# Attention stage of a language-model kernel: token turning moved to the front of a slot, output low parts and sums one slot later, u copies ahead of the products

## The chip, the cores and the metric

The kernel runs on one core of a Trainium2 chip. Its engines each run their own instruction queue in order and meet only at semaphores: TensorE (PE), VectorE (DVE), ScalarE (ACT), GpSimd (POOL) and SyncE (SP). The metric is the device time of one execution in microseconds (us), lower is better.

## The reference

32 sequences of 128 tokens, 256 channels, go through a tower of four state-space and MLP layers, then through the attention stage below, then through a mixture of experts. Only the attention stage is changed. `h` is the tower's output.

```
x = layernorm(h)
q = silu(conv(x @ Wq.T)); k = silu(conv(x @ Wk.T)); v = silu(conv(x @ Wv.T))   # causal, 4 taps
beta = sigmoid(x @ Wb.T); mix = sigmoid(x @ Wmix.T)
q, k = l2norm(q), l2norm(k)                      # 4 heads of 64
A = (I + tril(beta * k @ k.T, -1)) ** -1         # per head and chunk of 32 tokens
u, w = A @ (beta * v), A @ (beta * k)
for each of the 4 chunks:                        # a state S is carried along
    u_new = u_i - w_i @ S
    o_i = q_i @ S + tril(q_i @ k_i.T) @ u_new
    S = S + k_i.T @ u_new
o = mix * o + (1 - mix) * v
o = o * rsqrt(mean(o * o) + eps) * norm_w        # per head
h = h + o @ Wo.T
```

## The kernel before

The attention stage is `attention` (L665). Its 32 sequences lie in SBUF as `x`; four of them are a group `m` (eight groups), and two groups are a batch `b` (four batches), since the 32 x 32 systems of two groups are solved together on VectorE. The chunks are run without a carried state: `u` of the chunks so far is multiplied with the masked products of all of them.

The work is laid out in slots. Each engine runs the same loop `for s in range(FIRST, LAST)` and, in each slot, a fixed list of steps; a step runs in the slots that `group_at(s, rel)` or `batch_at(s, rel)` gives for its number `rel`. A batch starts every SPAN = 18 slots, its second group HALF = 6 slots after its first. A slot has no barrier: it is only a place in each engine's queue, and its length is what the waits make of it. Of one batch that starts at slot 0 (slots of the second group are 6 higher, of its outputs 4 higher):

- Slots -5 and -4: `stats_of` (DVE, L1062 and L1070) for two layernorms, `tower_norm` between them (L1076, L1079), and on POOL `rstd_of` and `shift_of` (L788 to L802), the last of which writes `nmr`.
- Slot -3: `normed` (ACT, L916) writes the normalised tokens `hn`, `turn_tokens` (PE, L1340) transposes them into the PSUM banks X, and `tokens_high` (ACT, L925) copies them out as the high part of `a_w`. Slot -2: `tokens_low` (DVE, L1084) writes the low part.
- Slots -1 to 4: six `projection` steps (PE, L1349), each followed by `first_tap` (ACT, L931), three taps on DVE (`taps`, L1094), `gate_out` and `square` (ACT, L943 and L949) and `sums` (PE, L1369).
- Slots 4 and 5: `products` (PE, L1387), copied out by `g_out` (ACT, L971) and `kq_out` (DVE, L1106). Slot 6: `turn_v` (PE, L1398) and `v_scaled` (DVE, L1117), which waits for `inv` of `scales` (POOL, L816 to L835, slot 5).
- Slots 12 to 17: the solution of the systems, all on DVE: `system`, `rows_of`, `pairs_of`, `left_of`, `corner_of`, `turned` (L1124 to L1193). The last writes `tt`.
- Slots 18 to 21 for the first group, 22 to 25 for the second: per chunk `earlier` (PE, L1410, u times g), `residual` (DVE, L1206), `solved` (PE, L1429 and L1431) and `u_out` (ACT, L988, copies u out of PSUM; the next `earlier` waits for it).
- Slots 22 and 26: `outputs` (PE, L1441) and `mixed` (DVE, L1215). Then `add_v` (L1222) and `out_squares` (ACT, L993) at 23 and 27, `sum_squares` (DVE, L1227) and `out_rstd` (POOL, L854, L857) at 24 and 28, `scaled` (L1232) at 25 and 29, `turn_out` (PE, L1451), `out_high` (ACT, L998) and `out_low` (DVE, L1236) at 26, 27, 30, 31, and `out_product` (PE, L1462) with `add_out` (DVE, L1241, adds into `x`) at 28, 29, 32, 33.

So while one batch is projected (slots 0 to 11 of its own), the batch before it is multiplied out, and in slots 12 to 17 DVE solves while PE has little to do. Tokens of a first group are turned in slots -3, 15, 33 and 51, those of a second group in slots 3, 21, 39 and 57.

Of the kernel before, what the change touches and what calls it, by code (L numbers as in the profile page):

```python
# [664 lines left out]
def attention(nc, sems, x, ident, half, lnf_sb, wqkv, wbm, wo, conv, norm_w):  # L665
# [10 lines left out]
    NC = P // C  # L676
    NCH = 3 * NH2
    NB = NG // 2
    ORDER = (2, 3, 0, 1, 4, 5)
    SPAN, HALF = 18, 6  # L680
    FIRST, LAST = -5, SPAN * NB + 16

    def group_at(s, rel):

        b, o = divmod(s - rel, SPAN)
        return 2 * b + o // HALF if 0 <= b < NB and o in (0, HALF) else None
# [6 lines left out]
    with ExitStack() as ctx:  # L693
# [215 lines left out]
        def _(act):  # L909
# [96 lines left out]

            for s in range(FIRST, LAST):
                for i in range(2):
                    m = group_at(s, 4 + i)
                    if m is not None:  # L1010
                        g_out(m, 2 * i)
                for p in range(NCH):
                    m = group_at(s, p)
                    if m is not None:
                        gate_out(m, p)
                        if p < 4:
                            square(m, p)
                m = group_at(s, -3)
                if m is not None:
                    normed(m)  # L1020
                    tokens_high(m)
                for p in range(NCH):
# [4 lines left out]
                if m is not None:  # L1027
                    gates(m)
                m = group_at(s, 4)
                if m is not None:  # L1030
# [6 lines left out]
                if m is not None:  # L1037
                    diagonal(m)
                for gi in range(2):
                    b = batch_at(s, SPAN + 5 + 4 * gi)  # L1040
                    if b is not None:
                        out_squares(2 * b + gi)
                    for h in range(2):
                        b = batch_at(s, SPAN + 8 + 4 * gi + h)
                        if b is not None:
                            out_high(2 * b + gi, h)
                for k in range(2 * NC):
                    b = batch_at(s, SPAN + k)
                    if b is not None:
                        u_out(2 * b + k // NC, k % NC)  # L1050


        @block.vector
        def _(dve):
# [194 lines left out]
            for s in range(FIRST, LAST):  # L1249
# [4 lines left out]
                for gi in range(2):  # L1254
                    b = batch_at(s, SPAN + 4 + 4 * gi)
                    if b is not None:
                        mixed(2 * b + gi)
                m = group_at(s, -2)
                if m is not None:
                    tokens_low(m)  # L1260
                for i in range(2):
                    m = group_at(s, 4 + i)
                    if m is not None:
                        kq_out(m, 2 * i)
# [20 lines left out]
                if m is not None:  # L1285
                    v_scaled(m)
                for gi in range(2):
                    for h in range(2):
                        b = batch_at(s, SPAN + 8 + 4 * gi + h)
                        if b is not None:  # L1290
                            out_low(2 * b + gi, h)
                    for j in range(2):
                        b = batch_at(s, SPAN + 10 + 4 * gi + j)
                        if b is not None:
                            add_out(2 * b + gi, j)
                b = batch_at(s, 12)
# [31 lines left out]
        def _(pe):  # L1328
# [136 lines left out]
            for s in range(FIRST, LAST):  # L1465
# [7 lines left out]
                for k in range(2 * NC):  # L1473
                    b = batch_at(s, SPAN + k)
                    if b is not None and k % NC:
                        earlier(2 * b + k // NC, k % NC)
                for i in range(2):
                    m = group_at(s, 4 + i)
                    if m is not None:
                        products(m, 2 * i)  # L1480
                for p in range(NCH):
                    m = group_at(s, p - 1)
                    if m is not None:
                        projection(m, p)
                m = group_at(s, -3)
                if m is not None:
                    turn_tokens(m)
                for p in range(4):
# [704 lines left out]
```

## Time and profile before

| what | value |
|---|---|
| median of 3 runs | 2051.89 us (2051.57 to 2054.41) |
| the profiled execution, its own time | 2051.84 us |
| its span, first to last instruction | 2050.0 us |
| attention stage in it | about 1040 to 1751 us |
| PE busy over the span | 1604.8 us (78%) |
| DVE busy over the span | 1269.2 us (62%) |
| ACT busy | 865.4 us (42%) |
| POOL busy | 571.2 us (28%) |

The profile is one execution, with start and duration of each instruction, merged into rows where alike ones follow each other. In square brackets a row shows the idle time of its engine just before it and what ended it. Busy PE is at one of two clocks, 1.2 or 2.4 GHz: the same 32 matmuls of a `solved` step take 3.62 or 1.97 us.

### The profile page before, as it was taken

To read this page: it belongs to the slowest core of one execution; us is meant where nothing else is said; L and a number is where in the kernel's file an instruction comes from. 1 tells how busy PE (TensorE), PEld (TensorE's weight loads), DVE (VectorE), ACT (ScalarE), POOL (GpSimd) and SP (SyncE) were. 2 spreads that over 40 slices of the span, in tenths; PEclk is the share of its full clock that TensorE was granted. 3 is DMA by queue.
4 is the path that set the end of the run, shared out by engine and by line. 5 is a ranking of instruction groups with operands and counts; after the bars stand their busy time and mean duration, and the time that the engine had idled before them with its cause. 6 is when DMAs were issued, how large, how long until landed. Compare 5 with 4: busy or idle time off the path is not lost. (4 is left out here: it accounts for less than half of the span.)

```text
span 2050.0 us, 34035 instructions
## 1 busy us (share of the span) xinstructions
PE 1604.8 (78%) x11108; PEld 1438.1 (70%) x11108; DVE 1269.2 (62%) x2834; ACT 865.4 (42%) x1508; POOL 571.2 (28%) x635
## 2 busy tenths in 40 slices
PE   2699999999999999999957378368548737545991
PEld 2598898898889888889845277357447637545990
DVE  4466676666766667666445855684774674564775
ACT  2255556545655555555434223223313402433550
POOL 5422213222322222222121212211302301574551
PEclk9799999999999999999977568667857957557996
DMA  5200001000010000000000000000000000535558
GB/s 132 73 1 0 0 11 42 0 0 0 11 42 0 0 0 1 1 0 0 1 22 1 0 1 1 1 1 1 1 0 1 1 1 1 169 110 143 157 150 269
DMA packets 54934, 68.97 MB, mean 34 GB/s; under 512 B 10240, under 2 KB 47872, under 8 KB 54816
## 3 DMA queue, kind: packets, MB, share of 16 engines
q1 hardware_dynamic: 45216, 43.25, 7.0%
q0 software_dynamic: 8448, 23.15, 3.7%
q8 instruction: 67, 1.10, 0.2%
q10 hardware_dynamic: 1152, 1.06, 0.2%
q14 instruction: 51, 0.42, 0.1%
HBM read 42.05 MB, written 25.38 MB: 33 GB/s over the span
## 5 line engine op out<-in xcount | busy, mean ns | idle before, releaser
L599 PEld LDWEIGHTS ACC<-w_w,g_w 128*128 128x128 f32 x3072 | 389.3, 188 | 46.1 <-DVE g_w L457 19.0
L599 PE MATMUL ACC<-w_w,g_w 128*128 128x256 f32 x3072 | 405.4, 282 | 16.1 <-DVE g_w L457 15.7
L585 PE MATMUL MID<-h,w_w 128*128 128x512 f32 x1536 | 404.8, 398 | 11.1 <-DVE h L386 11.1
L311 ACT ACTIVATE g_w<-MID,col 128x512 fp32r<-128x512 f32 x256 | 176.4, 689 | 386.8 <-PE MID L585 379.8
L457 DVE TENSOR_TENSOR g_w<-gfull,g_w 128x512 fp32r<-128x512 f32 x256 | 179.7, 702 | 240.1 <-ACT gfull L312 239.9
L585 PEld LDWEIGHTS MID<-h,w_w 128*128 128x128 f32 x1536 | 270.9, 189 | 59.5 <-DVE h L386 11.9
L192 POOL TENSOR_SCALAR veps<-mv 128x4 f32<-128x4 f32 x64 | 25.4, 397 | 664.0 <-DVE mv L374 664.0
L312 ACT ACTIVATE gfull<-MID,col 128x512 f32<-128x512 f32 x256 | 174.5, 682 | 0.0
L206 POOL TENSOR_TENSOR x<-x,b_bc (+2 forms) x128 | 132.5, 1064 | 55.1 <-DVE hn L380 55.1
L386 DVE TENSOR_TENSOR h<-full,h 128x512 fp32r<-128x512 f32 x128 | 101.4, 792 | 54.7 <-ACT full L262 51.8
L1349 PE MATMUL bk<-a_w,qkv_w 128*128 128x512 f32 x288 | 100.8, 498 | 30.0 <-DVE a_w L1084 25.1
L261 ACT ACTIVATE h<-TR,col 128x512 fp32r<-128x512 f32 x128 | 100.0, 781 | 54.7 <-PE TR L545 45.0
L1094 DVE SCALAR_TENSOR_TENSOR cv<-bk,cw,cv 128x508 f32<-128x508 f32 x144 | 106.4, 739 | 21.1 <-ACT cv L931 17.5
L567 PE MATMUL UY<-d_w,h 128*128 128x256 f32 x768 | 114.9, 286 | 0.0
L380 DVE TENSOR_SCALAR hn<-x,mv,rstd 128x256 f32 (+1 forms) x256 | 88.6, 409 | 35.2 <-POOL rstd L194 35.2
L567 PEld LDWEIGHTS UY<-d_w,h 128*128 128x128 f32 x768 | 103.3, 195 | 0.0
L1349 PEld LDWEIGHTS bk<-a_w,qkv_w 128*128 128x128 f32 x288 | 64.4, 239 | 53.3 <-DVE a_w L1084 24.4
L262 ACT ACTIVATE full<-TR,col 128x512 f32<-128x512 f32 x128 | 100.3, 783 | 0.0
L1340 PE MATMUL bk<-ident,hn 128*128 128x128 f32 x64 | 15.4, 422 | 107.7 <-ACT hn L916 107.7
L1742 POOL DMA_INDIRECT slot_out<-y,dest_i x80 | 76.8, 960 | 73.9 <-ACT y L1813 61.1
L545 PE MATMUL TR<-ident,hn 128*128 128x128 f32 x512 | 68.1, 277 | 33.8 <-DVE hn L380 33.8
L368 DVE BATCH_NORM_STATS2 stats<-x 128x6 f32 (+1 forms) x256 | 89.7, 413 | 6.1 <-DVE x L452 5.1
(241 smaller groups left out, 2919.0 us busy)
## 6 DMA issues: line engine op xcount, KB each, us to landing
xs<-slots SPq DMA_DIRECT2D x80, 129.0 KB, 2.2
st_w<-w SPq DMA_DIRECT2D x8, 1024.0 KB, 8.0
ys<-slot_out SPq DMA_DIRECT2D x16, 512.0 KB, 6.7
gu_w<-wgu SPq DMA_DIRECT2D x16, 256.0 KB, 4.1
out<-x SPq DMA_DIRECT2D x8, 512.0 KB, 7.4
dn_w<-wd SPq DMA_DIRECT2D x16, 128.0 KB, 4.4
slot_out<-y,dest_i POOLq DMA_INDIRECT x80, 2.6
slots<-pad SPq DMA_DIRECT2D x9, 129.0 KB
```

Source lines behind the costliest of these rows:

```text
L206: pool.tensor_tensor(xx, xx, b2_l, ALU.add).then_inc(b2_done, 1)
L261: act.activation(dst[:, HI, h, :], TR[h][:], ACT.Identity, scale=sc, bias=bi).then_inc(evac_done, 1)
L262: act.activation(full[:, h, :], TR[h][:], ACT.Identity, scale=sc, bias=bi).then_inc(evac_done, 1)
L311: act.activation(g_w[:, m, HI, :], MID[m][:], ACT.Gelu, bias=column(l, 8 + f)).then_inc(gelu_done, 1)
L312: act.activation(gfull[:, m, :], MID[m][:], ACT.Gelu, bias=column(l, 8 + f)).then_inc(gelu_done, 1)
L386: dve.tensor_tensor(dst[:, LO, h, :], full[:, h, :], dst[:, HI, h, :].bitcast(F32), ALU.subtract)\
L457: dve.tensor_tensor(g_w[:, m, LO, :], gfull[:, m, :], g_w[:, m, HI, :].bitcast(F32), ALU.subtract)\
L567: last_mm = pe.matmul(o, h1[:, a, h, tok], d_w[:, b, h, :], start=False, stop=(i == 5))
L585: last = pe.matmul(MID[m][:], w1_w[:, a, h, fs], h2[par][:, b, h, :], start=(i == 0), stop=(i == 5))
L599: last = pe.matmul(o, g_w[:, m, a, tok], w2_w[:, b, f, :], start=(f == 0 and i == 0 and t % 2 == 0), stop=(f == NF - 1 and i == 2), skip_g ...
L1094: dve.scalar_tensor_tensor(dst[:, :, k:P], src[:, :, 0:P - k], cw[:, c, 3 - k:4 - k], dst[:, :, k:P], ALU.mult, ALU.add)\
L1349: last = pe.matmul(CONV[p % 2][:], qkv_w[:, a, h, c * P:(c + 1) * P], a_w[m % 2][:, b, h, :], start=(i == 0), stop=(i == 5))
```

## The change

No instruction is added, removed or altered: steps change their place in the engines' lists. On ACT `normed` goes to the end of slot -4, `tokens_high` to the front of slot -3, and `u_out` from the end of a slot to just behind the gates. On PE `turn_tokens` goes to the front of slot -3, ahead of products and projection. On DVE `tokens_low` goes from slot -2 to -3, and `out_low` and `add_out` go from behind `v_scaled` in their slot to the front of the next slot. The loop is one slot longer.

```diff
-    FIRST, LAST = -5, SPAN * NB + 16
+    FIRST, LAST = -5, SPAN * NB + 17
...
             for s in range(FIRST, LAST):            # ACT
+                m = group_at(s, -3)
+                if m is not None:
+                    tokens_high(m)
                 for i in range(2):
                     m = group_at(s, 4 + i)
...
-                m = group_at(s, -3)
-                if m is not None:
-                    normed(m)
-                    tokens_high(m)
...
+                for k in range(2 * NC):
+                    b = batch_at(s, SPAN + k)
+                    if b is not None:
+                        u_out(2 * b + k // NC, k % NC)
                 m = group_at(s, 4)
                 if m is not None:
                     sums_out(m)
...
+                m = group_at(s, -4)
+                if m is not None:
+                    normed(m)
...
-                m = group_at(s, -2)                 # DVE
+                m = group_at(s, -3)
                 if m is not None:
                     tokens_low(m)
+                for gi in range(2):
+                    for h in range(2):
+                        b = batch_at(s, SPAN + 9 + 4 * gi + h)
+                        if b is not None:
+                            out_low(2 * b + gi, h)
+                    for j in range(2):
+                        b = batch_at(s, SPAN + 11 + 4 * gi + j)
+                        if b is not None:
+                            add_out(2 * b + gi, j)
...
-                        b = batch_at(s, SPAN + 8 + 4 * gi + h)
-                        if b is not None:
-                            out_low(2 * b + gi, h)
...
+                m = group_at(s, -3)                 # PE, behind earlier
+                if m is not None:
+                    turn_tokens(m)
                 for i in range(2):
                     m = group_at(s, 4 + i)
```

The first place is PE in slot 39 (and 21 and 57 alike), where a batch is multiplied out and the next one's second group of tokens is turned: `turn_tokens` is L1340, the projection L1349, `solved` L1431, `outputs` L1441. Before:

```order
L1410 MATMUL bk<-u,g 32x64 x16
L1349 MATMUL bk<-a_w,qkv_w 128x512 x6
L1340 MATMUL bk<-ident,hn 128x128 x8
L1369 MATMUL bk<-heads,sq 128x2 x4
L1431 MATMUL bk<-r,tt 32x64 x16
L1441 MATMUL bk<-u,kq 128x64 x16
```

and in the changed kernel, where every line number is 2 higher:

```order
L1412 MATMUL bk<-u,g 32x64 x16
L1342 MATMUL bk<-ident,hn 128x128 x8
L1351 MATMUL bk<-a_w,qkv_w 128x512 x6
L1371 MATMUL bk<-heads,sq 128x2 x4
L1433 MATMUL bk<-r,tt 32x64 x16
L1443 MATMUL bk<-u,kq 128x64 x16
```

The tokens are turned ahead of the projection instead of behind it.

The second place is DVE in the same slots: the statistics of slot 38, the taps and residual of slot 39, then `mixed` of slot 40. Before:

```order
L1062 BN_STATS stats<-x 128x6 x4
L1070 BN_AGGR mv<-stats 128x2 x4
L1094 SCALAR_TENSOR_TENSOR cv<-bk,cw,cv 128x4x127
L1094 SCALAR_TENSOR_TENSOR cv<-bk,cw,cv 128x4x126
L1094 SCALAR_TENSOR_TENSOR cv<-bk,cw,cv 128x4x125
L1206 TENSOR_TENSOR r<-v,bk 32x512 x2
L1215 TENSOR_TENSOR om<-bk,mixq 128x512 x2
L1084 TENSOR_TENSOR a_w<-bk,a_w 128x512 x2
```

and in the changed kernel:

```order
L1064 BN_STATS stats<-x 128x6 x4
L1072 BN_AGGR mv<-stats 128x2 x4
L1086 TENSOR_TENSOR a_w<-bk,a_w 128x512 x2
L1096 SCALAR_TENSOR_TENSOR cv<-bk,cw,cv 128x4x127
L1096 SCALAR_TENSOR_TENSOR cv<-bk,cw,cv 128x4x126
L1096 SCALAR_TENSOR_TENSOR cv<-bk,cw,cv 128x4x125
L1208 TENSOR_TENSOR r<-v,bk 32x512 x2
L1217 TENSOR_TENSOR om<-bk,mixq 128x512 x2
```

The low parts of the tokens now stand directly behind the statistics from which those tokens are made, ahead of taps and residual. In slots 15, 33 and 51 the same happens within the solution: they stand directly behind L1072 and ahead of `left_of` instead of in its successor slot.

The third place is ACT in slots 40 and 41, where `u_out` is L988, `sums_out` L959 and `g_out` L971. Before:

```order
L971 ACTIVATE g<-bk 128x2x128 x2
L943 ACTIVATE qkv_t<-cv 128x512
L931 ACTIVATE cv<-bk,cw 128x512
L959 ACTIVATE ssn<-bk 128x32
L971 ACTIVATE g<-bk 128x2x128 x2
L988 ACTIVATE u<-bk 32x512 x2
L971 ACTIVATE g<-bk 128x2x128 x2
L943 ACTIVATE qkv_t<-cv 128x512
```

and in the changed kernel:

```order
L971 ACTIVATE g<-bk 128x2x128 x2
L943 ACTIVATE qkv_t<-cv 128x512
L931 ACTIVATE cv<-bk,cw 128x512
L988 ACTIVATE u<-bk 32x512 x2
L959 ACTIVATE ssn<-bk 128x32
L971 ACTIVATE g<-bk 128x2x128 x4
L943 ACTIVATE qkv_t<-cv 128x512
```

The copy of u stands ahead of the sums and of the second g copy of its slot.

## Rows read from the trace of the kernel before

**Rows 1.** Busy time by stretch (PE, PEld, DVE, ACT, POOL), then PE's granted clock.
```profile
1379.00:1399.00 20.00, 14.38 (x82) 13.66 (x80) 4.55 (x8) 6.18 (x11) 3.26 (x4) 0.58 0.00 1
```

**Rows 2.** Waits from 1057 to 1760 us: engine, line, waited for, total us, times, longest.
```profile
PE bk L1340 <- ACT hn L916: 107.7, 8, 28.5
```

**Rows 3.** Timeline, all engines, slots 32 to 33: start, us, engine, line, operation.
```profile
1325.36 0.38 DVE L1070 BATCH_NORM_AGGREGATE mv<-stats 128x2 f32<-128x6 f32 x4
...
1329.97 1.97 PE L1340 MATMUL bk<-ident,hn 128*128 128x128 f32 x8 [18.72 <-ACT hn L916]
...
1334.53 0.69 DVE L1241 TENSOR_TENSOR x<-x,bk 128x512 f32<-128x512 f32 x1 [8.79 <-PE bk L1462]
```

**Rows 4.** Timeline, all engines, slots 15 to 16.
```profile
1163.52 3.60 POOL L788 TENSOR_SCALAR veps<-mv 128x4 f32<-128x4 f32 x1 [8.11 <-DVE mv L1070]
...
1173.65 0.69 DVE L1084 TENSOR_TENSOR a_w<-bk,a_w 128x512 fp32r<-128x512 f32 x1 [0.16 <-ACT a_w L925]
```

**Rows 5.** Timeline, all engines, slots 2 to 4.
```profile
1081.32 0.38 DVE L1070 BATCH_NORM_AGGREGATE mv<-stats 128x2 f32<-128x6 f32 x4
...
1087.23 1.97 PE L1340 MATMUL bk<-ident,hn 128*128 128x128 f32 x8 [8.76 <-ACT hn L916]
...
1089.08 1.47 DVE L1084 TENSOR_TENSOR a_w<-bk,a_w 128x512 fp32r<-128x512 f32 x2 [5.20 <-ACT a_w L925]
...
1090.70 2.08 PE L1387 MATMUL bk<-qkv_t 64*128 64x256 f32 x8
...
1093.87 1.51 DVE L1094 SCALAR_TENSOR_TENSOR cv<-bk,cw,cv 128x508 f32<-128x508 f32 x2
```

**Rows 6.** Timeline, all engines, slots 38 to 40.
```profile
1377.59 2.30 DVE L1094 SCALAR_TENSOR_TENSOR cv<-bk,cw,cv 128x508 f32<-128x508 f32 x3
...
1379.92 1.30 DVE L1206 TENSOR_TENSOR r<-v,bk 32x512 f32<-32x512 f32 x2
1379.92 0.63 ACT L943 ACTIVATE qkv_t<-cv 128x512 f32<-128x512 f32 x1 [3.31 <-DVE cv L1094]
...
1383.23 1.97 PE L1340 MATMUL bk<-ident,hn 128*128 128x128 f32 x8 [3.89 <-ACT hn L916]
...
1386.62 3.62 PE L1431 MATMUL bk<-r,tt 128*32 128x64 f32 x32
...
1390.17 7.09 PE L1441 MATMUL bk<-u,kq 128*128 128x64 f32 x32
...
1393.96 0.69 DVE L1215 TENSOR_TENSOR om<-bk,mixq 128x512 f32<-128x512 f32 x1 [12.73 <-PE bk L1441]
...
1399.33 2.08 PE L1387 MATMUL bk<-qkv_t 64*128 64x256 f32 x8 [2.07 <-DVE a_w L1084]
```

**Rows 7.** Timeline of PE, slots 41 to 44.
```profile
1409.58 3.54 PE L1410 MATMUL bk<-u,g 128*32 128x64 f32 x32 [1.20 <-ACT u L988]
...
1423.70 1.98 PE L1410 MATMUL bk<-u,g 128*32 128x64 f32 x32 [2.30 <-ACT u L988]
...
1431.20 1.97 PE L1410 MATMUL bk<-u,g 128*32 128x64 f32 x32 [1.00 <-ACT u L988]
...
1435.48 1.97 PE L1431 MATMUL bk<-r,tt 128*32 128x64 f32 x32
1437.39 3.79 PE L1441 MATMUL bk<-u,kq 128*128 128x64 f32 x32
```

**Rows 8.** Timeline of DVE, slots 41 to 48.
```profile
1424.92 1.48 DVE L1206 TENSOR_TENSOR r<-v,bk 32x512 f32<-32x512 f32 x2
...
1471.26 1.29 DVE L1117 TENSOR_TENSOR v<-bk,inv 128x512 f32<-128x512 f32 x2 [4.93 <-POOL inv L824]
```

**Rows 9.** Timeline, all engines, the last batch's end.
```profile
1712.94 1.97 PE L1410 MATMUL bk<-u,g 128*32 128x64 f32 x32 [1.57 <-ACT u L988]
...
1732.17 1.21 DVE L1227 TENSOR_REDUCE ossn<-osq 128x16 f32<-128x1024 f32 x1
1732.31 2.93 PE L1462 MATMUL bk<-wo_w,ow 128*128 128x256 f32 x12 [0.78 <-DVE x L1241]
...
1738.66 1.08 PE L1451 MATMUL bk<-ident,om 128*128 128x128 f32 x4 [3.42 <-DVE x L1241]
```

More of the change, by code:

```diff
@@ L1046, in _ @@
                             out_high(2 * b + gi, h)
-                for k in range(2 * NC):
-                    b = batch_at(s, SPAN + k)
-                    if b is not None:
-                        u_out(2 * b + k // NC, k % NC)
         @block.vector
@@ L1286, in _ @@
                     v_scaled(m)
-                for gi in range(2):
-                    for h in range(2):
-                        b = batch_at(s, SPAN + 8 + 4 * gi + h)
-                        if b is not None:
-                            out_low(2 * b + gi, h)
[L1292 to L1295, printed above, removed]
                 b = batch_at(s, 12)
@@ L1484, in _ @@
                         projection(m, p)
-                m = group_at(s, -3)
-                if m is not None:
-                    turn_tokens(m)
                 for p in range(4):
```

## The prediction

> **What bounds the kernel now.** Only the attention stage changes, so I read it alone, first by stretches, then slot by slot. No engine is full there; what sets the length is who waits last in each stretch. The list of waits names the one the change aims at: PE stood idle 107.7 us in front of the turning of tokens, in 8 places, for `hn` [rows 2]. That is not what can be won. In the three longest of them PE has nothing due, because DVE solves the systems meanwhile and the next thing that counts, `tt`, comes from DVE. So I split a batch of 18 slots in three parts.
>
> Solution (slots 30 to 35 and alike): DVE sets the length. It has one long hole, 8.79 us ahead of `add_out` [rows 3]. The reader is to see its chain: DVE ends the statistics at 1325.74, POOL and ACT make `hn` from them, PE turns it from 1329.97 on, and only behind that in PE's queue stands the output product for which DVE waits.
>
> Slots 36 to 40: a chain over PE, ACT and DVE. PE waits 3.89 us for `hn`, and afterwards it is slow: `solved` takes 3.62 us and the outputs 7.09 [rows 6], against 1.97 and 3.79 for the same matmuls elsewhere [rows 7]. In the 20 us of that stretch the granted clock is 0.58 [rows 1], so most of it is at 1.2 GHz. DVE has 12.73 us of idle time there [rows 6].
>
> Slots 41 to 47: the chain goes `solved`, `u_out`, `earlier`, `residual`, `solved`. PE waits for the copy of u three times, 1.20, 2.30 and 1.00 us [rows 7], because ACT has the sums, the g copies, squares or diagonals in front of it.
>
> **The chain that moves.** From the end of the aggregation (1325.74) to PE's turning is 4.23 us [rows 3]. From the start of the turning to the end of both low parts is 3.32 us (1087.23 to 1090.55) [rows 5]. So wherever `tokens_low` stands directly behind the statistics, it ends 7.55 us after them; DVE works about 1.3 us of these and idles 6.2. This is the price of the change, and it stands in seven places: slots 3, 15, 21, 33, 39, 51, 57. (Before the first batch nothing else was there anyway.) I go through them.
>
> **Slot 15.** In the first solution there was no output product to wait for, and DVE had no hole: the low parts were taken a slot later with hardly a wait (0.16 us before the second). Now 6.2 us of idle time are put into an engine that sets the length: +5.8 us. One bound from below needs care. In this place POOL's first small instruction took 3.60 us beside a long DVE product, and the low parts came 10.9 us after the statistics (from 0.1 before 1163.52 to 1174.34) [rows 4]; by that row the price would be about 9.3. I take 5.8, because DVE will stand still while POOL works, as it did in [rows 3]. The Trainium skill (GPSIMD Engine Reference, 1. Specifications) says the same: POOL shares its SBUF interface with VectorE and contends with DVE instructions that have two SBUF inputs. By that rule the 3.60 us goes away together with the DVE product, and the two rows agree with it.
>
> **Slots 33 and 51.** Here 6.2 us of idle time take the place of the 8.79. The output product no longer stands in DVE's way, since its sum is a slot later, behind `left_of`. -2.6 us each, -5.2 together. The other steps moved within the solution (two low parts, two sums of 0.7 us) remain inside it and their inputs are long there, so they cost their own time as before: nothing.
>
> **Slot 3** (first batch, projections only). Statistics end at 1081.70, low parts at 1089.25, then taps of 2.3 us to 1091.55 (they stood ahead of the wait before), `gate_out` 0.63 [rows 6] to 1092.2, and from the products to the next taps it is 3.17 us (1090.70 to 1093.87) [rows 5]: 1095.4 where it was 1093.87. At the fast clock it would be a microsecond less. I take +1.0.
>
> **Slots 21, 39, 57.** Statistics end at 1377.56, low parts at 1385.1, taps at 1387.4, the first half of the residual at 1388.1 (2.30 and half of 1.30 [rows 6]). `solved` can start then, 1.5 us later than the 1386.62 of before. At an unchanged clock the outputs end 1.5 us later too (1398.8 for 1397.26), but the products behind them no longer wait 2.07 us for the low parts [rows 6]: they start at 1398.8 instead of 1399.33. -0.5 us each, -1.5 together. DVE's stall is hidden by its 12.73 us of idle time; if that cover were gone it would cost up to 6.2 in each of the three. PE's wait does not go away either: the turning comes 4.2 us after the statistics, and PE has finished `earlier` just when these end. What can change is the clock. The projection now follows directly behind the turning and no longer lies before the gap, so PE is busier just ahead of `solved` and outputs. Were both at 2.4 GHz, they would take 5.76 us instead of 10.71 [rows 6, 7], 5.0 less. Bounds of this term: 0 and -15 us over three places, and I take 0 for the sum, since the stretch before was slow for almost 20 us although PE was working through it [rows 1].
>
> **Slots 41 to 44** (three batches; 59 to 62 and 23 to 26 alike). With `u_out` directly behind the gates the copies run while `solved` runs, and PE can go on as soon as it is through with its own work. The 1.20 goes in full. Of the 2.30 some 1.7 passes, because the residual follows DVE's taps with hardly a wait already [rows 8]: DVE is late next. Of the 1.00 about 0.3 passes for the same reason. 3.2 us of 4.5. The sums copy, now behind u, is some microsecond later; it leads to `inv`, which is used a slot and a half later: nothing. The chain of low parts of the output in slots 44 to 46 is the same sequence as before, since between "end of this slot" and "front of the next" DVE has nothing: nothing.
>
> **Slot 46.** One exception: the sum of squares stood behind a sum into x of 0.69 us [rows 3] and now stands ahead of it. It leads over POOL to `inv`, for which DVE waits 4.93 us at 1471.26 [rows 8]. -0.6 us. With the 3.2: -3.8 per batch, -11.4 in three.
>
> **The end.** In the last batch the copy of u also passes the squares: the 1.57 goes [rows 9]. The last group's sum of squares started at 1732.17 behind a wait for the output product, and can start 3.4 us earlier; then the second product (1732.31, 2.93 long) and its sum into x bind, and the turning of the output starts at 1736.05 instead of 1738.66 [rows 9]: -2.6. Together -4.2.
>
> **The sum.** 5.8 - 5.2 + 1.0 - 1.5 - 11.4 - 4.2 = -15.5 us. The profiled execution took 2051.84 us, which is the median of the runs (2051.89) within 0.05. 2051.8 - 15.5 = 2036.3; I forecast 2036.
>
> **Rivals.**
>
> *The clock helps.* Turning and projection together bring PE to 2.4 GHz before the outputs in one to three of the slots 21, 39, 57: another 5 to 15 us, 2021 to 2031. For it: PE's work there is denser than before. Against it: the wait of 4 us ahead of it remains, and such a wait was followed by slow matmuls [rows 6].
>
> *The copies of u win little.* The waits of 4.5 us per batch are real, but another engine is late by as much; DVE sits right behind PE at 1424.92 [rows 8]. If only the 1.20 passes, each batch loses 2.0 of the 3.2, and with slot 15 at 9.3 instead of 5.8 the sum is -6: 2046.
>
> *The stall counts everywhere.* Slower than before: if DVE's 12.73 us of idle time in slots 39 and 40 are not spare, but the taps and residual behind the low parts are what PE and ACT wait for, each of slots 21, 39, 57 costs 6.2 us instead of winning 0.5. The sum is then -15.5 + 1.5 + 18.6 = +4.6: 2056. It decides from the point at which the residual of slot 39, now 6.2 us plus two low parts later, delays `solved` by more than the 2.07 us that the products win back; I have 1.5, so this is near.
>
> *Nothing moves.* The order of the queues shows that the steps do stand elsewhere, so this would have to be gains and stalls that cancel: the u copies at half and slot 15 at 9.3, slots 33 and 51 at nothing. Within 4 us of 2052.
>
> **How the numbers follow.** Forecast (2032 to 2041) 0.48, clock helps 0.22, copies win little (2041 to 2047.7) 0.14, nothing moves 0.08, slower 0.08. The first three are faster by more than 0.2% (4.1 us, about what a measurement of this kernel can tell from no change): 0.84; within it 0.08, slower 0.08. The range reaches from 2021, two or three places with a fast clock, to 2046, the case of small gains; above and below it lie about 2 in 10.
>
> **What would show it.** Each step has a row in the profile of the changed kernel. In slots 33 and 51 DVE should idle about 6 us ahead of the low parts of `a_w` and nowhere else in the solution; in slot 15 the same 6 us should appear, with POOL's first instruction short. In slots 21, 39 and 57 DVE should idle some 6 us ahead of the low parts and less than 12.7 ahead of `mixed`, `solved` should start 8 to 11 us after the statistics, and the length of the outputs (7.1 or 3.8) gives the clock. The waits of `earlier` for u should be gone but for the first of each batch, whose order is unchanged. The time from one batch's `v_scaled` in slot 12 to the next should fall by about 7 us. I would be wrong if a new wait stood behind `normed` on ACT, which now holds ACT's queue until POOL has delivered `nmr`: queued behind it are only the tokens' high parts, the gate of the taps and the next copy of u. And I would be wrong if `mixed` waited for DVE instead of for PE.

## The result, and the profile after

The changed kernel takes 2019.86 us (median of 4 runs, 2016.31 to 2026.71), the kernel before 2051.73 (4 runs, 2049.01 to 2054.41). The ratio is 0.9849, 95% interval 0.982 to 0.9878: faster by about 32 us, twice the 15.5 I forecast, and 1.1 us below the lower end of the range. The profiled execution took 2016.31 us, so its numbers stand 3.5 us below the median.

The page of the changed kernel: span; busy time of the engines; PE's granted clock over 40 slices.

```profile
span 2014.5 us, 34035 instructions
...
PE 1580.6 (78%) x11108; PEld 1417.6 (70%) x11108; DVE 1269.3 (63%) x2834; ACT 866.5 (43%) x1508; POOL 566.4 (28%) x635
...
PEclk8699999999999999999987668758857958557995
```

The first thing to see is PE's busy time. The same 11108 matmuls take 1580.6 us where they took 1604.8, so 24.2 us less, and the span shrank by 35.5; the other 11.3 are idle time of PE. The change alters no matmul; what differs is how many of them ran at 2.4 instead of 1.2 GHz. Not all of the 24.2 is time won: 5.3 of it lie in the second and third solution, where DVE sets the length and a faster PE only waits longer.

The waits of the changed kernel in the attention stage (engine, line, waited for, total us, times, longest):

```profile
PE bk L1342 <- ACT hn L916: 94.0, 8, 25.2
...
DVE a_w L1086 <- ACT a_w L925: 47.7, 15, 6.0
...
DVE om L1217 <- PE bk L1443: 28.9, 15, 6.8
```

PE's wait for `hn` is still 94.0 us for the 107.7 of [rows 2], and DVE's waits in front of the low parts rose from 11.3 us to 47.7, up to 6.0 in one place. Yet the kernel is faster.

**The solution.** Timeline of all engines, slots 14 to 15 and 32 to 33 of the changed kernel (start, us, engine, line, operation), beside [rows 4] and [rows 3]:

```profile
1162.15 0.38 DVE L1072 BATCH_NORM_AGGREGATE mv<-stats 128x2 f32<-128x6 f32 x4
...
1162.62 0.23 POOL L788 TENSOR_SCALAR veps<-mv 128x4 f32<-128x4 f32 x1 [8.11 <-DVE mv L1072]
...
1168.54 0.69 DVE L1086 TENSOR_TENSOR a_w<-bk,a_w 128x512 fp32r<-128x512 f32 x1 [6.00 <-ACT a_w L925]
...
1316.32 0.38 DVE L1072 BATCH_NORM_AGGREGATE mv<-stats 128x2 f32<-128x6 f32 x4
...
1322.70 0.69 DVE L1086 TENSOR_TENSOR a_w<-bk,a_w 128x512 fp32r<-128x512 f32 x1 [6.00 <-ACT a_w L925]
1324.16 0.68 DVE L1243 TENSOR_TENSOR x<-x,bk 128x512 f32<-128x512 f32 x1
```

The stall of 6.00 us stands in both places, and the sum into `x` (L1243) no longer waits. POOL's first instruction takes 0.23 us with DVE idle, where it took 3.60 beside DVE's product [rows 4]. The Trainium skill (GPSIMD Engine Reference, 1. Specifications) says that POOL shares its SBUF interface with VectorE and contends with DVE instructions that have two SBUF inputs; by these two rows the trace agrees.

**Slots 38 to 40.** Timeline of all engines, beside [rows 6]:

```profile
1366.35 0.38 DVE L1072 BATCH_NORM_AGGREGATE mv<-stats 128x2 f32<-128x6 f32 x4
...
1370.92 1.57 PE L1342 MATMUL bk<-ident,hn 128*128 128x128 f32 x8 [4.02 <-ACT hn L916]
...
1372.31 0.69 DVE L1086 TENSOR_TENSOR a_w<-bk,a_w 128x512 fp32r<-128x512 f32 x1 [5.58 <-ACT a_w L925]
...
1376.84 1.97 PE L1433 MATMUL bk<-r,tt 128*32 128x64 f32 x32 [1.05 <-DVE r L1208]
1378.74 3.79 PE L1443 MATMUL bk<-u,kq 128*128 128x64 f32 x32
1380.85 0.69 DVE L1217 TENSOR_TENSOR om<-bk,mixq 128x512 f32<-128x512 f32 x1 [3.45 <-PE bk L1443]
1382.46 1.14 PE L1389 MATMUL bk<-qkv_t 64*128 64x256 f32 x8
```

The wait of 4.02 us for `hn` is still there, and `solved` and the outputs now run at the fast clock behind it: 1.97 and 3.79 us for 3.62 and 7.09. In slot 21 it went the same way; in slot 57 it did not. From the start of the aggregation (L1070, now L1072) to the end of the outputs, the busy time with counts of PE, PEld, DVE, ACT and POOL, then the granted clock; before:

```profile
1377.18:1397.27 20.09, 16.20 (x97) 15.10 (x94) 4.60 (x10) 6.18 (x11) 3.58 (x5) 0.62 0.00 1
```

and after:

```profile
1366.35:1382.46 16.11, 11.04 (x97) 10.07 (x95) 5.89 (x12) 6.29 (x11) 3.57 (x5) 0.89 0.00 1
```

PE's idle time rose, from 3.89 us to 5.07, and its busy time for 97 matmuls fell by 5.16, with the granted clock from 0.62 to 0.89.

**Behind the outputs.** Stretch from the end of a first group's outputs to the start of `v_scaled` two slots on (slots 23, 24 and alike), busy time with counts of PE, PEld, DVE, ACT, POOL, then the granted clock. Before, the three batches:

```profile
1226.40:1260.50 34.10, 28.56 (x249) 24.25 (x250) 15.19 (x25) 11.88 (x25) 7.68 (x8) 0.77 0.00 1
1397.30:1429.90 32.60, 27.06 (x249) 22.77 (x250) 15.19 (x26) 11.88 (x25) 7.68 (x8) 0.81 0.00 1
...
1563.20:1600.70 37.50, 31.85 (x250) 27.13 (x250) 15.32 (x26) 11.90 (x26) 7.68 (x8) 0.73 0.00 1
```

and after:

```profile
1228.40:1253.40 25.00, 24.34 (x250) 21.16 (x250) 13.94 (x24) 11.27 (x25) 7.68 (x8) 0.93 0.01 1
1382.50:1409.20 26.70, 26.01 (x250) 22.04 (x250) 13.91 (x24) 11.37 (x25) 7.68 (x8) 0.87 0.01 2
1543.40:1570.90 27.50, 26.82 (x250) 22.91 (x250) 13.99 (x23) 11.56 (x25) 7.68 (x8) 0.84 0.01 1
```

These six rows hold most of the result. They hold the same 250 matmuls. PE's idle time (length less PE's busy time) was 5.54, 5.54 and 5.65 us and is 0.66, 0.69 and 0.68: 14.7 us less, the waits for the low parts and for u of [rows 6, 7]. Its busy time was 87.5 us in all and is 77.2: 10.3 us less, by the granted clock, 0.73 to 0.81 before and 0.84 to 0.93 after.

**Where the time went.** Both attention stages cut at the same steps, in us, worked out from the timelines. "Multiplied" goes from the end of `tt` to `v_scaled` of the next batch's second group.

| part | before | after | measured | forecast |
|---|---|---|---|---|
| first batch, projections | 83.3 | 83.7 | +0.4 | +1.0 |
| first solution | 45.0 | 50.9 | +5.9 | +5.8 |
| second and third solution | 55.4, 54.6 | 53.1, 53.0 | -3.9 | -5.2 |
| fourth solution | 38.7 | 38.7 | 0 | 0 |
| multiplied: `tt` to outputs | 32.6, 32.4, 33.2 | 32.9, 31.7, 33.7 | +0.1 | +4.5 |
| multiplied: outputs | 7.1, 7.1, 4.1 | 3.8, 3.8, 7.1 | -3.6 | 0 |
| multiplied: to first `v_scaled` | 34.1, 32.6, 37.5 | 25.0, 26.7, 27.5 | -25.0 | -14.7 |
| multiplied: to second `v_scaled` | 41.9, 41.4, 41.3 | 40.5, 40.4, 40.5 | -3.2 | -2.7 |
| the end | 69.5 | 64.2 | -5.3 | -4.2 |
| sum | | | -34.6 | -15.5 |

The forecast's -12.9 for the multiplied part is split here as its own steps give it: +1.5 per batch to the outputs; behind them -2.0 (from the 1.5 later to the 0.5 earlier) and -2.9 (the u waits of 1.2 and 1.7); then -0.9. The table compares one execution of each kernel, so its clock terms hold for that pair.

### The profile page after: what moved, and what is told of

The parts are those of the page before. It is cut to its first block and busy times, and to the rows that moved or that the text cites. A ratio compares the mean times of both kernels' runs of the same rounds, so it can differ in the third digit from the quotient of the medians.

```text
span 2014.5 us, 34035 instructions
## 1 busy us (share of the span) xinstructions
PE 1580.6 (78%) x11108; PEld 1417.6 (70%) x11108; DVE 1269.3 (63%) x2834; ACT 866.5 (43%) x1508; POOL 566.4 (28%) x635
## 5 line engine op out<-in xcount | busy, mean ns | idle before, releaser
L599 PE MATMUL ACC<-w_w,g_w 128*128 128x256 f32 x3072 | 405.5, 282 | 15.3 <-DVE g_w L457 14.9
L943 ACT ACTIVATE qkv_t<-cv 128x512 f32<-128x512 f32 x48 | 30.2, 630 | 170.9 <-DVE cv L1096 170.8
L545 PE MATMUL TR<-ident,hn 128*128 128x128 f32 x512 | 68.1, 277 | 34.6 <-DVE hn L380 34.6
```

The source lines that it names most:

```text
L599: last = pe.matmul(o, g_w[:, m, a, tok], w2_w[:, b, f, :], start=(f == 0 and i == 0 and t % 2 == 0), stop=(f == NF - 1 and i == 2), skip_g ...
```

## The experiments

Two ideas compete. By the prediction alone, each edit is worth the waits that it takes away, less the stall. By the clock, a wait of PE taken away ahead of dense work also turns the matmuls behind it from 1.2 to 2.4 GHz. In the recorded expectations, Theory A is that the prediction's waits are priced rightly and that the clock behind the turning of the tokens is what it lacks; Theory B does without that clock, and in the run of the u copies says instead that these were undervalued. All ratios are to the kernel before, run beside the experiment. Its medians were 2051.53 (13 runs), 2049.79 (9) and 2053.59 (7) in the three sets. Totals are compared by ratios, single profiles only stretch by stretch: the second `v_scaled` of the first batch, ahead of which the edits change almost nothing, starts anywhere from 1132.4 to 1148.0 us in the profiles of these kernels.

### The three parts, one by one

**Only the copy of u moved.**

```diff
+                for k in range(2 * NC):
+                    b = batch_at(s, SPAN + k)
+                    if b is not None:
+                        u_out(2 * b + k // NC, k % NC)
                 m = group_at(s, 4)                 # ACT
                 if m is not None:
                     sums_out(m)
...
-                        u_out(2 * b + k // NC, k % NC)
```

> The kernel before with the copies of u alone moved to just behind the gates. Theory A (the terms of the prediction were right, and what was missing is the granted clock that follows the turning of the tokens): the copies are worth 3.2 us in each of three batches and 1.6 at the end, so 11 us less than before. Theory B (the copies were undervalued, the whole 4.5 us of waits per batch and the faster clock behind them count): 18 to 25 us less. In both the waits of PE for u in front of L1410 fall from 17.7 us to about 5.

Measured: 2043.77 us, ratio 0.995 (0.9925 to 0.9976), 10 us less. PE's waits for u fall from 17.7 us to 5.8. The waits were priced rightly: behind the outputs PE idles 2.8 us less per batch, for the 2.9 forecast there. The total fits too, but it does not tell the theories apart. In this profile PE is also busy 4.6 us less in those three stretches, and the outputs are 3.5 us shorter (7.1, 3.8, 3.8 us), though the tokens did not move; the first batch, which the edit does not touch, took 7.8 us longer in it. The interval of the total is 5 to 15 us.

**Only the tokens moved** (`normed`, `tokens_high`, `turn_tokens`, `tokens_low` as in the change; the rest as before).

```diff
+                m = group_at(s, -4)                # ACT, ahead of u_out
+                if m is not None:
+                    normed(m)
```

> The kernel before with the tokens alone moved: normed, high parts, turning and low parts at the places of the changed kernel, copies of u and output steps as before. By the terms of the prediction without any clock: slot 15 +5.8, slots 33 and 51 -1.3 each (the sum into x still waits for the output product there), slot 3 +1.0, slots 21, 39 and 57 -0.5 each, together +2.7 us. Theory A adds the clock: 5 us less in at least two of slots 21, 39, 57 and some more behind them, so 7 to 15 us less than before. Theory B: no change to 3 us more.

Measured: 2073.68 us, ratio 1.0098 (1.0068 to 1.0128): slower by 20 us, which neither theory had. The timeline of all engines, slots 38 to 39:

```profile
1380.64 0.38 DVE L1072 BATCH_NORM_AGGREGATE mv<-stats 128x2 f32<-128x6 f32 x4
...
1383.10 2.07 ACT L916 ACTIVATE hn<-x,nmr,rstd 128x256 f32<-128x256 f32 x4 [5.62 <-POOL nmr L802]
1385.19 1.07 ACT L988 ACTIVATE u<-bk 32x512 f32<-32x512 f32 x2
...
1385.83 3.59 PE L1412 MATMUL bk<-u,g 128*32 128x64 f32 x32 [6.39 <-ACT u L988]
```

ACT waits 5.62 us in `normed` for POOL, and the copy of u, long possible, is queued behind it; PE waits 6.39 us for that copy. Over the stage PE waits 36.5 us for u in 16 places, and the outputs take 7.1 us in all three batches. I had seen that `normed` holds ACT's queue and had named the next copy of u among what is queued behind it, but gave this no price; in this kernel the copy of the same slot stands behind it too.

**Only the output's low parts and sums moved.**

```diff
+                        b = batch_at(s, SPAN + 9 + 4 * gi + h)
+                        if b is not None:
+                            out_low(2 * b + gi, h)
...
+                        b = batch_at(s, SPAN + 11 + 4 * gi + j)
+                        if b is not None:
+                            add_out(2 * b + gi, j)
```

> The kernel before with the output's low parts and sums alone a slot later. The sum into x then no longer stands in DVE's queue behind the output product of slots 33 and 51, and the tokens' low parts are still a slot later, so the 8.8 us of idle time go twice without a stall in their place: -17; the squares -0.6 three times, the end -2.6, together about 22 us less than before. Theory B makes no other forecast here. If it is under 10 us, the hole in the solution was not on the path.

Measured: 2019.8 us, ratio 0.9845 (0.981 to 0.9881), 32 us less (24 to 39) where 22 were expected. This part alone gives as much as the whole change. Timeline of DVE, slot 33:

```profile
1323.14 1.28 DVE L1084 TENSOR_TENSOR a_w<-bk,a_w 128x512 fp32r<-128x512 f32 x2
...
1324.81 0.69 DVE L1241 TENSOR_TENSOR x<-x,bk 128x512 f32<-128x512 f32 x1 [0.39 <-PE bk L1462]
```

The hole of 8.79 us [rows 3] is 0.39, with no stall in its place, and the two solutions are 47.2 and 46.8 us long instead of 55.4 and 54.6, 16 us together for the 17 expected. Two terms were larger than expected. The outputs of slots 21, 39 and 57 take 4.4, 3.8 and 4.3 us, 5.7 less in all, though neither tokens nor copies of u were moved: the fast clock reaches them here without the new order of turning and projection. And the end is 5.5 us shorter instead of 2.6.

**The change, with the tokens' low parts back in the later slot.**

```diff
-                m = group_at(s, -3)                # DVE, behind mixed
+                m = group_at(s, -2)
                 if m is not None:
                     tokens_low(m)
```

> The changed kernel with the low parts of the tokens back in slot -2, all else as changed. It takes the wait out of DVE's queue: 5.8 us in slot 15 and 6.2 in slots 33 and 51, 18 in all. In slots 3, 21, 39 and 57 taps and residual no longer stand behind that wait, which may give 1 to 3 us each, but the products wait again for low parts behind mixed (2.07 us each). 18 to 25 us less than the changed kernel: 1995 to 2002. If the stall of DVE is hidden, no change.

Measured: 2011.6 us, ratio 0.9796 (0.9762 to 0.9829). The solutions became 18 us shorter, as expected, but the kernel only some 8 to 11, which misses the 18 to 25. The stretches behind the outputs are 10.3 us longer than in the change, 6.3 by PE's idle time and 4.0 by its busy time. The wait ahead of the products came back; timeline of PE, slot 40:

```profile
1380.86 1.13 PE L1389 MATMUL bk<-qkv_t 64*128 64x256 f32 x8 [2.07 <-DVE a_w L1086]
```

### Two parts at a time

> The kernel before with the copies of u and the tokens moved, the output steps as before. With the tokens alone moved the kernel was 22 us slower than before, and PE waited 36.5 us for u. Theory C (ACT stands still in normed at the end of a slot, and a copy of u queued behind it holds PE up; ahead of it, it does not): that wait is gone here, each of slots 20, 38 and 56 gives back some 6 us and the clock behind them, and the kernel is level with or below the one with the copies of u alone: 2030 to 2045. If the loss came from VectorE's stall in slots 21, 39 and 57, it stays: 2055 to 2065.

> The kernel before with the copies of u and the output steps moved, the tokens where they were. The two alone gave about 10 and 32 us. They act in different slots, so 35 to 45 us together: 2007 to 2016. By this the moving of the tokens adds nothing to the changed kernel or costs it up to 10 us: it puts 6 us into the solution three times and gives back clock in slots 21, 39, 57.

The copy of u with the tokens: 2027.98 us, ratio 0.9884 (0.9848 to 0.9919). The copy of u with the output steps: 2011.43 us, ratio 0.9796 (0.9769 to 0.9823). The second is as expected; the first is 2 us below Theory C's 2030 to 2045 and far from the 2055 to 2065 of a loss by DVE's stall. Ratios of the family, turned into us by the 2052 of the kernel before:

| | tokens as before | tokens moved |
|---|---|---|
| neither | 0 | +20 |
| u | -10 | -24 |
| output steps | -32 | not run |
| u and output steps | -42 | -31 (the change) |

The worth of a part depends on what stands beside it. The tokens' move costs 20 us alone and gains 14 once u stands ahead of `normed`. With the output steps moved too it costs 11, because the hole that used to hide its stall is gone: with u and output steps alone the first three solutions take 44.9, 46.8 and 46.8 us, in the change 50.9, 53.1 and 53.0 (18.5 more), of which the shorter stretches behind give back a part.

### The clock by itself

**Turning behind the projection again.** In the changed kernel, PE's `turn_tokens` goes back behind `projection`; everything else stays.

```diff
-                m = group_at(s, -3)                # PE
-                if m is not None:
-                    turn_tokens(m)
                 for i in range(2):
                     m = group_at(s, 4 + i)
...
                         projection(m, p)
+                m = group_at(s, -3)
+                if m is not None:
+                    turn_tokens(m)
```

> The changed kernel with the turning of the tokens back behind the projection on TensorE, all else as changed. In slots 21, 39 and 57 solved waits for the residual of VectorE either way, so without any effect of the clock the time stays within 3 us of the changed kernel. Theory A (clock: the projection behind the turning is what has PE at 2.4 GHz in time for solved and outputs, 1.97 and 3.79 us in slots 21 and 39 of the changed kernel): solved and outputs are back at 3.62 and 7.09, 5 us more in two places and 2 to 4 us more behind each, 10 to 18 us slower than the changed kernel.

Measured: 2026.62 us (5 runs, 2021.62 to 2036.62), ratio 0.9897 (0.9875 to 0.9919), some 7 to 10 us slower than the change, for the 10 to 18 expected; the two intervals just meet (0.9875 and 0.9878). The outputs take 7.1, 4.4 and 7.1 us in slots 21, 39 and 57, for 3.8, 3.8 and 7.1 in the change. Timeline of PE, slots 38 and 39:

```profile
1384.06 1.56 PE L1342 MATMUL bk<-ident,hn 128*128 128x128 f32 x8 [2.42 <-ACT hn L916]
1385.41 1.71 PE L1371 MATMUL bk<-heads,sq 128*128 128x2 f32 x8
...
1389.96 3.62 PE L1433 MATMUL bk<-r,tt 128*32 128x64 f32 x32 [2.85 <-DVE r L1208]
1393.51 4.37 PE L1443 MATMUL bk<-u,kq 128*128 128x64 f32 x32
```

The wait for `hn` is shorter than the change's 4.02, but a second, 2.85 us, now stands directly ahead of `solved`, and that runs at 1.2 GHz. In the change the projection stands between the wait for `hn` and `solved` and fills this second wait down to 1.05 us.

**Matmuls that compute nothing.** To test the clock with no step moved at all, 12 matmuls of 128 x 512 write to a free bank ahead of the turning in slots 21, 39 and 57, where PE waits anyway. Their output is never read.

```diff
+            def keep_busy(n):
+                for i in range(n):
+                    pe.matmul(OUT[:], qkv_w[:, HI, 0, 0:P], qkv_w[:, HI, 0, 0:512], start=True, stop=True)
...
                 m = group_at(s, -3)
                 if m is not None:
+                    if m % 2 and m > 1:
+                        if m > 3:
+                            pe.wait_ge(S["x_out"], 2 * (m - 3))
+                        keep_busy(12)
                     turn_tokens(m)
```

> The kernel before with 12 matmuls of 128 x 512 added in front of the turning of the tokens in slots 21, 39 and 57, into a bank that is free there; their result is used by nothing. They fill the 3.9 us in which PE waits for the tokens. Theory A: PE stays at 2.4 GHz, solved and outputs take 1.97 and 3.79 instead of 3.62 and 7.09, and the time falls by 5 us in each of two or three places and by some more behind them: 10 to 20 us less than before. If the clock is not the cause, no change, or up to 3 us more.

Measured, in the kernel before: 2034.14 us, ratio 0.9935 (0.9912 to 0.9957), 13 us less. Timeline of PE, slots 38 and 39, beside [rows 6]:

```profile
1368.91 2.90 PE L1333 MATMUL bk<-qkv_w 128*128 128x512 f32 x12
1372.97 1.09 PE L1344 MATMUL bk<-ident,hn 128*128 128x128 f32 x8 [1.16 <-ACT hn L916]
...
1374.78 1.97 PE L1435 MATMUL bk<-r,tt 128*32 128x64 f32 x32
1376.68 3.79 PE L1445 MATMUL bk<-u,kq 128*128 128x64 f32 x32
```

More work in PE's queue, no wait of another engine removed, and `solved` and outputs run at 2.4 GHz in all three batches. This is the term that I had put at 0, measured without the change. Up to the end of the outputs the three batches of this profile are 14.9 us shorter, my whole bound of 15. Behind the outputs PE idles as before (16.8 us in the three stretches, 16.7 before) and is busy 5.8 us less, where I had no term. In the total, by the ratio, 13 us of it are left (9 to 18).

> The changed kernel with the same 12 matmuls in front of the turning in slots 21, 39 and 57. Theory A: in the profiled execution only the outputs of slot 57 were slow (7.09), so there is 5 to 8 us to win there and little in the two others: 2010 to 2016, and a smaller spread between runs. Otherwise no change.

In the changed kernel the same: 2009.41 us (4 runs, 2001.49 to 2021.86), ratio 0.9812 (0.976 to 0.9865). The interval overlaps with the change's own, so by itself this gain is open, and the spread did not become smaller but twice as wide (20.4 us for 10.4). The profile shows where the fill does not reach, a DVE wait behind it (timeline of PE, slot 21, then slot 57):

```profile
1214.21 1.09 PE L1346 MATMUL bk<-ident,hn 128*128 128x128 f32 x8 [1.07 <-ACT hn L916]
...
1219.81 3.62 PE L1437 MATMUL bk<-r,tt 128*32 128x64 f32 x32 [2.31 <-DVE r L1208]
1223.36 7.09 PE L1447 MATMUL bk<-u,kq 128*128 128x64 f32 x32
...
1537.93 1.97 PE L1437 MATMUL bk<-r,tt 128*32 128x64 f32 x32 [2.32 <-DVE r L1208]
```

The wait ahead of `solved` is 2.31 us in slot 21 and 2.32 in slot 57, with the same steps ahead of it; `solved` is slow behind the first and fast behind the second. So a short wait there does not decide the clock by its length.

**The low parts late, with fills.** `low_late_fill` adds to the kernel with the late low parts those 12 matmuls, and 10 more at the end of each solution ahead of the first `solved`, started by DVE's progress:

```diff
+                b = batch_at(s, SPAN)
+                if b is not None:
+                    if b:
+                        pe.wait_ge(S["x_out"], 4 * b)
+                    pe.wait_ge(S["ps_r"], b * 30 + 28)
+                    keep_busy(10)
```

> The changed kernel with the low parts in slot -2, with the 12 matmuls of the two runs before, and with 10 more in front of the first solved of each batch, started some 5 us before tt is there. With them the first solved and earlier (3.6 us each at 1.2 GHz) should take 2.0 each: 3 us in each of four batches on top of the 5 to 8 of the other fill. 1990 to 2000. If a fill runs past its gap, it costs up to 1 us in each place.

> The changed kernel with the low parts in slot -2 and only the 12 matmuls in front of the turning. The other fill, ahead of the first solved, did not raise the clock (3.58 and 3.62 us for solved and earlier), so leaving it out should cost nothing: 2003 to 2008. If it did help, 2010.

With both fills: 2005.45 us, ratio 0.9797 (0.9773 to 0.9821), which misses its 1990 to 2000. With the 12 matmuls alone (`low_late_fill3`): 2002.87 us, ratio 0.9743 (0.9718 to 0.9769), at the low end of what was expected. So the second fill won nothing, and the profile with both shows how (timeline of PE, slot 36):

```profile
1338.37 3.58 PE L1435 MATMUL bk<-v,tt 32*32 32x64 f32 x32 [5.16 <-issue]
...
1342.86 3.62 PE L1416 MATMUL bk<-u,g 128*32 128x64 f32 x32 [0.90 <-ACT u L988]
```

It was placed too early: 5.16 us of idle time followed it (5.1 to 5.2 in three of the four batches), and the matmuls behind them were slow as ever.

### A version that beats both

What late low parts cost is the 2.07 us wait ahead of the products and the clock behind it. They stood there behind `mixed` in their slot, which waits for the outputs. So they go ahead of it:

```diff
+                m = group_at(s, -2)                # DVE
+                if m is not None:
+                    tokens_low(m)
                 for gi in range(2):
                     b = batch_at(s, SPAN + 4 + 4 * gi)
                     if b is not None:
                         mixed(2 * b + gi)
-                m = group_at(s, -3)
-                if m is not None:
-                    tokens_low(m)
```

> The changed kernel with the low parts in slot -2 and there ahead of mixed, so that the products of slots 22, 40 and 58 do not wait 2.07 us for them behind the outputs. 6 us less than with the low parts behind mixed (2011.6), 2004 to 2008, if nothing else is late there; no change if PE or ACT is late by as much.

Measured: 1992.09 us (4 runs, 1983.91 to 1997.41), ratio 0.9705 (0.9678 to 0.9732). Faster than expected, 60 us below the kernel before and 28 below the change. It differs from the kernel with late low parts by the place of two DVE instructions per group, 6 us of waits, and gained about 19 by the medians and by the ratios. The stretch behind the outputs, first in the kernel with late low parts (columns as above), then in this one:

```profile
1226.30:1256.60 30.30, 27.60 (x249) 23.17 (x250) 15.11 (x26) 11.60 (x25) 7.68 (x8) 0.83 0.00 1
...
1533.60:1564.00 30.40, 27.55 (x249) 23.17 (x250) 15.20 (x25) 11.54 (x25) 7.67 (x8) 0.83 0.01 1
```

```profile
1212.10:1237.20 25.10, 24.40 (x250) 20.99 (x250) 13.95 (x24) 11.27 (x25) 7.67 (x8) 0.93 0.01 1
...
1512.40:1537.60 25.20, 24.40 (x250) 20.98 (x250) 14.03 (x24) 11.25 (x25) 7.67 (x8) 0.93 0.01 2
```

In these two batches idle time falls by about 2.0 us each, busy time by 3.2. In the middle batch (28.8 and 26.5 us) only the idle time fell. Over the three, idle time fell by 6.2 us, as expected, and busy time by 6.5: here the wait cost as much again through the clock of what follows. That is 12.8 us. The intervals of the two ratios leave 6 to 31 us for the edit, so the rest of the 19 may be none of its doing: the two profiles differ by another 12.3 us ahead of the first batch's second `v_scaled`, where this edit moves nothing.

Not run were low parts ahead of `mixed` with the tokens' turning left where it was. The kernel with u and output steps alone stands at 2011.43, so the 19 us between it and this one are not divided between turning and low parts.

## Why the prediction was wrong

Direction right, size wrong: -31.9 us by the medians, -15.5 forecast. By its own steps:

- **Slot 15**, +5.8: measured +5.9, with the 6.00 us stall and POOL at 0.23 us. Right, also in taking 5.8 and not 9.3.
- **Slots 33 and 51**, -2.6 each: -2.3 and -1.6. Right in kind; I had taken the 8.79 us hole of the second batch for the third as well, whose hole was 8.07.
- **Slot 3**, +1.0: from the aggregation to the next taps it was 12.55 us [rows 5] and is 13.5. Right; the whole first batch shows +0.4.
- **Slots 21, 39, 57**, -0.5 each with the clock at 0. **This is the step that failed.** I put the clock term at 0, since the stretch before was slow "although PE was working through it", and so a denser order would hardly change that. It did: up to the end of the outputs the three batches took 3.5 us less instead of 4.5 more, with fast outputs in two of three. The fill in the kernel before shows that the term exists with nothing moved: 13 us by the ratio. My bounds of 0 and -15 also ended at the outputs. The clock carries on behind them: the 250 matmuls that follow give another 10.3 us that no step of mine had. The two together are 18.3 of the 18.8 us missing in the multiplied part, in this pair of profiles. The rival "the clock helps" had the mechanism, but its 5 to 15 us end at the outputs as well.
- **Slots 41 to 44**, -3.2 per batch: right. The edit alone gave 10 us by the ratio (8 by the medians), forecast 9.6 for three batches and 1.6 at the end, though with some of the clock in it; the idle time behind the outputs fell by 4.9 us per batch, the waits for the products and for u as priced. The rival in which the copies win little fell with this.
- **Slot 46 and the second `v_scaled`**, -0.9: measured -1.4, -1.0 and -0.8.
- **The end**, -4.2: -5.3. In the last batch the turning of the output waits 1.25 us instead of 3.42 [rows 9].
- **The stall counts everywhere** (the slower rival) fell: `mixed` idles 3.45 us where it idled 12.73, so DVE's cover in slot 39 held, and `solved` started 10.1 us after the statistics, inside the 8 to 11 I had named.

The reason for the 0 was a row misread. [Rows 1] are 20 us that hold the 3.89 us wait itself and what runs behind it, and PE was busy for 14.38 of them. The projection directly ahead of that wait ran fast in the kernel before, 1.67 us where the same six take 2.93 in the solution (timeline of PE, slot 39):

```profile
1377.67 1.67 PE L1349 MATMUL bk<-a_w,qkv_w 128*128 128x512 f32 x6
```

So the slow matmuls stood behind the wait and not ahead of it, and the term should have been priced at both ends.

Two things I argued only from the whole change proved true only of the whole. That ACT's `normed` holds nothing important depends on u standing ahead of it (the tokens' move alone: 20 us slower). That the tokens' stall replaces a hole in slots 33 and 51 counts as a gain only as long as one credits both edits together: the output steps alone remove the hole without any stall, and the change would be some 8 to 11 us faster with its tokens left where they were.

What stays open is which of the slots 21, 39 and 57 get the fast clock. Slot 57 of the changed kernel has nearly the waits of slot 39, 4.03 us for `hn` and then a shorter one for the residual, and came out slow (timeline of PE):

```profile
1527.17 1.09 PE L1342 MATMUL bk<-ident,hn 128*128 128x128 f32 x8 [4.03 <-ACT hn L916]
...
1532.77 3.62 PE L1433 MATMUL bk<-r,tt 128*32 128x64 f32 x32 [0.66 <-DVE r L1208]
```

The turning right behind the long wait is still fast here, and the matmuls after it are slow; in slot 39 the turning is slower (1.57 us) and `solved` is fast again. Also not settled is how much of the clock's gain belongs to the order of turning and projection and how much to the waits that went. The lengths of the outputs in the three slots, one profile each, speak for both:

| kernel | slots 21, 39, 57, us |
|---|---|
| before | 7.1, 7.1, 4.0 |
| only copies of u | 7.1, 3.8, 3.8 |
| only tokens | 7.1, 7.1, 7.1 |
| only output steps | 4.4, 3.8, 4.3 |
| u and tokens | 3.8, 7.1, 3.8 |
| u and output steps | 4.4, 4.2, 4.3 |
| the change | 3.8, 3.8, 7.1 |
| the change, turning behind the projection | 7.1, 4.4, 7.1 |
| the change, low parts late | 3.8, 3.8, 3.8 |
| before, with 12 matmuls | 3.8, 3.8, 3.8 |

The output steps alone had mostly fast outputs with the old order. So the new order is not needed for the fast clock; that it helps rests on the kernel with the turning back behind the projection, whose interval just meets the change's.

## What to carry to other kernels

Before pricing a moved wait, look at the granted clock ahead of it and behind it, each by itself, and price the matmuls there at both clocks up to the next long wait, not only up to the next step. A stall that hides in another's hole has to be priced again when the same change removes the hole; here one step left a slot later, and ahead of the step that waits, was worth 28 us. In an in-order queue ask of every wait that moves which copy now stands behind it.

## What the runs showed of the hardware

- Twelve matmuls that compute nothing, in three places, made the kernel 13 us faster (ratio 0.9935): with them in the wait, `solved` and the outputs behind it took 1.97 and 3.79 us for 3.62 and 7.09. Ten more that ended 5.16 us ahead of the next work won nothing.
- Half-speed matmuls stood behind short waits of PE: `solved` took 3.62 us behind waits of 2.31 and 2.85. Length alone does not tell which: fast ones stand behind a wait of 2.32 in the same profile as the 2.31, and behind waits of 4.02 and 1.05 us in the change's slots 38 and 39.
- The clock came out differently in two executions of the same code. The first batch is the same in the kernel before and in the one with only u moved, but by the windows of the two profiles (columns as above, the kernel before first)

```profile
1058.40:1141.70 83.30, 61.84 (x278) 49.25 (x279) 42.78 (x82) 33.71 (x67) 17.18 (x24) 0.68 0.00 1
```

```profile
1056.90:1148.00 91.10, 69.90 (x278) 56.17 (x279) 42.79 (x82) 33.71 (x67) 17.16 (x24) 0.61 0.00 1
```

it took 83.3 and 91.1 us, with the same 278 matmuls at a mean granted clock of 0.68 and 0.61. The Trainium skill (TensorE: Matmul & The Clock Gate, Part 1: The HAM clock gate) says that the number of slow matmuls at a kernel's start varies from run to run; these two rows show a like difference in the middle of a kernel. So a stretch of one profile can be off by 8 us for this reason alone. The totals above rest on medians and ratios; the division into steps rests on single profiles.
